# One more wait on GpSimd: a step's row gathers begin when the rows of the step before have landed

## The chip, the cores and the metric

The kernel runs on one core of a Trainium2 chip. The metric is the time of one execution on the device in microseconds (us). One execution was also taken by the hardware profiler, which records every instruction of the five engines and the DMA packets; its times count from the first instruction of the span. The engines are called PE (TensorE, with PEld for its weight loads), DVE (VectorE), ACT (ScalarE), POOL (GpSimd) and SP (SyncE).

## What is computed

The reference runs two graph networks over one graph of 12,500 nodes and 412,500 edges, the edges sorted by their destination node, with a residual and a layer norm after each. The core of it:

```python
# first network: two convolutions
norm = dis[r] * ew * dis[c]
msg  = (x @ W.T)[r] * norm[:, None]
out  = segment_sum(msg, c) + b
# second network: edge encoder, then two steps of
ce  = concatenate([e, n[senders], n[receivers]])
e   = e + ln(mlp(ce))
agg = segment_sum(e, receivers)
n   = n + ln(mlp(concatenate([n, agg])))
```

`x[r]` and `n[senders]` are gathers: for every edge one row of a node table is fetched, by an index that is different for each edge and in no order.

## The kernel before

**Passes.** The edges are cut into 3,224 tiles of 128. Eight tiles (1,024 edges) are one step, and 403 steps are one edge pass. `edge_loop` is called four times, one pass after the other: g1 (first convolution together with the edge encoder; tiles named `g_...`, table `xs_d`, 16 floats a row), g2 (second convolution, table `ys_d`, 16 floats a row), and s0 and s1 (the two message steps of the second network, tiles named `s_...`, table `ta_d`, 64 floats a row). Between the passes stand short node phases.

**A step on the engines.** Each engine has a program of its own that `drive` writes out: eleven steps unrolled, then a loop over eight steps, then the rest. A line such as `if stage(j, L_GA)` says how many steps an engine lags behind the index `j`. Engines meet only at semaphores: `done(eng, sem, j, off)` waits until another engine has finished step `j - off`, and `landed(eng, sems, n, i, b, off)` until the `n` transfers of step `j - off` have landed.

**The gathers.** In a step GpSimd (the program `pool`) issues eight indirect DMAs (line 720), one for each tile, each fetching 128 rows into one of eight rotating buffers `gt[k]`. They count on the semaphores `s_g[k]`, one for each buffer, which rows of the program call `e_g0` to `e_g7`. The indices stand in `ix`, which SP loads for four steps at once. Before the change GpSimd waits at the head of a step for the indices (`e_ix`) and, for the buffer to be free, for work of eight steps ago: `v_msg` (`e_vmsg`) in g1 and g2, `p_pre` (`e_ppre`) in s0 and s1.

**Who uses the rows.** In g1 and g2 DVE multiplies the rows of a step with the edge weights (line 749), PE sums them by destination with one-hot matrices (line 863) and ACT copies the sums out (line 793). In s0 and s1 PE transposes the rows of a step into PSUM (line 842), adds the receivers' part (line 848) and the edges' own (line 851), and the rest of the edge network follows on ACT, PE and DVE. Both uses begin with `landed(eng, s_g, G, ...)` for that step. SP loads the next indices after the same kind of wait.

Of the kernel before, what the change touches and what calls it, by code (L numbers as in the profile page):

```python
# [13 lines left out]
G = 8  # L14
# [41 lines left out]
def build(nc, a, out):  # L56
    ctx = ExitStack()
    with ctx:
# [5 lines left out]
        def mark(name):  # L64
            return Mark(ctx.enter_context(nc.semaphore(name)))
# [503 lines left out]
        def drive(eng, step, tail):  # L569

            for j in range(11):
                step(j, j // 8, j % 8)
            with eng.Fori(1, (NIST - 3) // 8) as i:
                for b in range(3, 11):
                    step(i * 8 + b, i, b)
            for j in range(NIST, NIST + tail):
                step(j, j // 8, j % 8)
# [5 lines left out]
        def stage(j, off):  # L583

            return not isinstance(j, int) or 0 <= j - off < NIST

        def done(eng, sem, j, off):

            v = j - (off - 1)
            if not isinstance(v, int) or v > 0:  # L590
                eng.wait_ge(sem.sem, v + sem.base)

        def landed(eng, sems, n, i, b, off):

            d = len(sems)
            gen = i * (8 // d) + (b - off) // d
            if not isinstance(gen, int) or gen >= 0:
                m = sems[(b - off) % d]
                eng.wait_ge(m.sem, (gen + 1) * (16 * n) + m.base)

        def settle(eng, sem):

            eng.sem_inc(sem, 1)
# [3 lines left out]
        def onehot(eng, P, columns, j):  # L607
# [12 lines left out]
        s_ix, s_g, s_z, s_so, s_ro, s_dl = [[mark(f"e_{n}{b}") for b in range(m)]  # L620
                                            for n, m in (("ix", 2), ("g", 8), ("z", 8), ("so", 2), ("ro", 2), ("dl", 2))]

        def edge_loop(tag, FG, table, seg_d, mlp=None, attr=False, expand=False, zsrc=None, zw=None, zout=None, ew2=None):


            L_GA = 2 if expand else 3
# [4 lines left out]
            with ExitStack() as c:  # L631
# [76 lines left out]
                def pool(eng):  # L708
                    def step(j, i, b):
                        if stage(j, L_GA):  # L710
                            k, r, h = (b - L_GA) % 8, (b - L_GA) % 4, (b - L_GA) // 4 % 2
                            if r == 0 or isinstance(j, int):
                                eng.wait_ge(s_ix[h].sem, (i + (b - L_GA) // 8 + 1) * 16 + s_ix[h].base)
                            if expand:
                                done(eng, p_pre, j, L_GA + 8)
                            if ew2 is not None:
                                done(eng, v_msg, j, L_GA + 8)
                            settle(eng, s_m[1])
                            for s in range(G):
                                eng.indirect_dma_start(out=gt[k][:, s, :], out_offset=None, in_=table[:, :],  # L720
                                                       in_offset=bass.IndirectOffsetOnAxis(ap=ix[h][:, r * G + s:r * G + s + 1], axis=0),
                                                       ).then_inc(s_g[k].sem, 16)
                    drive(eng, step, L_GA)
# [680 lines left out]
```

## Time and profile before

| | before |
|---|---|
| median of 3 runs (lowest to highest) | 18429.03 us (18409.03 to 18438.31) |
| the profiled execution, its own time | 18413.02 us |
| its span, first to last instruction | 18411.2 us |
| busy: POOL | 13009.8 us (71%) |
| busy: PE, PEld | 10881.9 us (59%), 8681.0 us (47%) |
| busy: DVE, ACT | 7868.2 us (43%), 3026.4 us (16%) |
| moved by DMA over the span | 85 GB/s |

Busy is the time in which an engine runs instructions of its own; semaphore waits, branches and the issuing of plain DMAs don't count. An indirect DMA does count on POOL, for the time in which POOL makes it, not for the time in which the rows travel.

### The profile page before, as it was taken

Reading aid. Unit: us, or ns where it says so; the run is one execution under the profiler, and the core shown is the slowest. Engines: PE = TensorE matmul, PEld = TensorE weight load, DVE = VectorE, ACT = ScalarE, POOL = GpSimd, SP = SyncE. Lnnn points to the kernel's source line nnn. Section 1 sums busy time; section 2 is a strip of 40 time slices with the busy share of each in tenths; the row PEclk is TensorE's granted clock in tenths of the full one; section 3 lists DMA queues with packets and bytes.
Section 4 is the critical chain, followed back from the end, with each engine's and each line's share of the span. In section 5 each row is a group of like instructions: output and inputs, shape, how many; then the busy total and the mean of one; then the engine's idle time right before and its main releaser. Section 6 shows DMA issues by size and latency. Waiting matters only on the chain. (4 is left out here: it accounts for less than half of the span.)

```text
span 18411.2 us, 256036 instructions
## 1 busy us (share of the span) xinstructions
PE 10881.9 (59%) x61970; PEld 8681.0 (47%) x61970; DVE 7868.2 (43%) x22504; ACT 3026.4 (16%) x5247; POOL 13009.8 (71%) x13518
## 2 busy tenths in 40 slices
PE   0566666665233333333387777777766666677767
PEld 0454555454233333333255555555545555555555
DVE  2444444444111111111145555555555555555543
ACT  0233333332000000000021111111121111111111
POOL 2677777777677777777547777777757777777772
PEclk9766666666555555555568888888877888877775
DMA  1222222222111111111135555555535445445440
GB/s 60 62 70 68 70 68 70 68 71 68 21 14 14 14 13 14 14 14 14 12 101 156 155 155 156 155 155 154 157 79 130 130 129 133 129 130 132 129 120 13
DMA packets 2031268, 1570.78 MB, mean 85 GB/s; under 512 B 1340117, under 2 KB 1497177, under 8 KB 2029449
## 3 DMA queue, kind: packets, MB, share of 16 engines
q10 hardware_dynamic: 932082, 898.84, 15.1%
q0 software_dynamic: 446304, 295.04, 11.2%
q1 hardware_dynamic: 652511, 373.44, 7.4%
q14 instruction: 319, 2.61, 0.1%
q8 instruction: 52, 0.85, 0.0%
HBM read 961.50 MB, written 604.22 MB: 85 GB/s over the span
## 5 line engine op out<-in xcount | busy, mean ns | idle before, releaser
L720 POOL DMA_INDIRECT s_gt<-ta_d,s_ix x6448 | 6215.7, 964 | 2329.0 <-issue 1945.3
L863 PE MATMUL psw<-g_R,g_P 128*128 128x80 f32 (+1 forms) x12896 | 2611.5, 366 | 2942.3 <-DVE g_R L749 2614.2
L863 PEld LDWEIGHTS psw<-g_R,g_P 128*128 128x128 f32 x12896 | 2508.3, 298 | 3381.9 <-issue 3381.9
L720 POOL DMA_INDIRECT g_gt<-ys_d,g_ix x3224 | 3057.2, 948 | 1042.6 <-issue 982.7
L720 POOL DMA_INDIRECT g_gt<-xs_d,g_ix x3224 | 3054.7, 947 | 1020.5 <-issue 982.2
L749 DVE TENSOR_TENSOR g_R<-g_gt,ew 128x128 f32<-128x128 f32 x806 | 248.6, 308 | 4576.5 <-DMA g_gt<-ys_d,g_ix 3442.7
L863 PEld LDWEIGHTS psw<-s_R,s_P 128*128 128x128 f32 x12896 | 1744.9, 209 | 606.7 <-issue 601.6
L842 PE MATMUL ps<-ident,s_gt 128*128 128x128 f32 x3224 | 705.7, 358 | 2138.8 <-DMA s_gt<-ta_d,s_ix 2138.0
L863 PE MATMUL psw<-s_R,s_P 128*128 128x64 f32 x12896 | 1655.8, 286 | 12.8 <-DVE s_R L762 8.6
L842 PEld LDWEIGHTS ps<-ident,s_gt 128*128 128x128 f32 x3224 | 454.2, 177 | 2369.7 <-issue 1445.5
L848 PE MATMUL ps<-s_Pt,s_Bw 128*64 128x128 f32 x12896 | 1362.8, 380 | 0.0
L851 PE MATMUL ps<-s_z,zw 128*128 128x512 f32 x1612 | 1289.9, 892 | 0.0
L851 PE MATMUL ps<-g_z,e_w 16*128 16x512 f32 x806 | 545.6, 763 | 1231.6 <-DMA g_z<-in_attr_t 1231.6
L848 PEld LDWEIGHTS ps<-s_Pt,s_Bw 128*64 128x64 f32 x12896 | 1074.5, 195 | 207.9 <-issue 207.9
L793 ACT ACTIVATE g_sg<-psw 128x640 f32<-128x640 f32 (+1 forms) x806 | 395.2, 490 | 4680.2 <-PE psw L863 4680.2
L608 DVE TENSOR_TENSOR g_P<-ps,dlT 128x1024 f32<-128x1024 f32 x806 | 982.8, 1219 | 396.0 <-PE psw L863 385.7
L608 DVE TENSOR_TENSOR s_P<-psw,dlT 128x1024 f32<-128x1024 f32 x806 | 980.8, 1217 | 213.6 <-PE psw L863 212.5
L779 ACT ACTIVATE s_sq<-ps 128x512 f32<-128x512 f32 x806 | 481.2, 597 | 2871.7 <-issue 1889.5
L788 ACT ACTIVATE s_hT<-ps 128x512 f32<-128x512 f32 x806 | 480.7, 596 | 2837.0 <-PE ps L851 2809.4
L831 PE MATMUL ps<-e_w,s_hT 128*128 128x128 f32 x6448 | 917.3, 288 | 3.1 <-ACT s_hT L788 3.1
L754 DVE TENSOR_REDUCE s_ss<-s_sq 128x8 f32<-128x512 f32 x806 | 547.0, 679 | 854.9 <-ACT s_sq L779 815.9
L734 DVE SCALAR_TENSOR_TENSOR s_rT<-ps,gct,s_z 128x512 f32<-128x512 f32 x403 | 302.3, 750 | 1269.6 <-DMA e_d<-s_rT 1263.2
(289 smaller groups left out, 13160.1 us busy)
## 6 DMA issues: line engine op xcount, KB each, us to landing
s_dl<-dl_d SPq DMA_DIRECT2D x404, 512.0 KB
seg_d<-s_sg ACTq DMA_DIRECT2D x806, 256.0 KB
seg_d<-g_sg ACTq DMA_DIRECT2D x403, 320.0 KB
z_d<-g_rT ACTq DMA_DIRECT2D x403, 256.0 KB
s_z<-z_d ACTq DMA_DIRECT2D x403, 256.0 KB
s_Bw<-tb_d ACTq DMA_DIRECT2D x3224, 32.0 KB
s_Bw<-tb_d SPq DMA_DIRECT2D x3224, 32.0 KB
s_gt<-ta_d,s_ix POOLq DMA_INDIRECT x6448
```

Of the source, the lines that this page charges most:

```text
L608: return eng.tensor_tensor(P[:, :, :], bc(columns.rearrange("p (o e) -> p o e", o=1), [128, G, 128]), bc(dlT[:, bass.ds(j * G, G)].rearran ...
L720: eng.indirect_dma_start(out=gt[k][:, s, :], out_offset=None, in_=table[:, :], in_offset=bass.IndirectOffsetOnAxis(ap=ix[h][:, r * G + s:r ...
L734: eng.scalar_tensor_tensor(out=rT[k][:, :], in0=ps[5][:, :], scalar=gct[1][:, 0:1], in1=zt[kz][:, :], op0=ALU.mult, op1=ALU.add).then_inc( ...
L754: eng.reduce_sum(ss[:, :], sq[k][:, :, :], axis=AX.X)
L779: eng.activation(sq[k][:, :, :].rearrange("p s f -> p (s f)"), ps[2 + k][:, :], ACT.Square).then_inc(a_sq.sem, 1)
L788: eng.activation(hT[k][:, :], ps[k][:, :], ACT.Silu).then_inc(a_h.sem, 1)
L793: eng.activation(sg[k][:, :].rearrange("p (t f) -> p t f", t=G), psw[:, 0:G * SP_].rearrange("p (t f) -> p t f", t=G)[:, :, 0:FS], ACT.Cop ...
L831: eng.matmul(ps[2 + k][:, 128 * q:128 * q + 128], hT[k][:, 128 * q:128 * q + 128], mlp[0][:, :], start=q == 0, stop=False, skip_group_chec ...
L842: eng.matmul(ps[k][:, 128 * q:128 * q + 128], rows[:, 128 * q:128 * q + 128], ident[:, :], start=q == 0, stop=False, is_transpose=True, sk ...
L848: eng.matmul(ps[k][half:half + 64, 128 * q:128 * q + 128], Bw[(b - L_PRE) % 4][:, t, :], Pt[k][:, 128 * t:128 * t + 128], start=False, sto ...
L851: eng.matmul(ps[k][:, :], (e_w0 if attr else zw)[:, :], zt[(b - L_PRE) % DZ][:, :], start=not expand, stop=True, skip_group_check=True).th ...
L863: last = eng.matmul(psw[:, SP_ * t:SP_ * t + FS], P[k][:, s, :], R[k][:, s, :], start=True, stop=True)
```

## The change

One line is added to `pool`. Ahead of a step's eight gathers GpSimd now also waits until all eight gathers of the step before have landed.

```diff
                             if ew2 is not None:
                                 done(eng, v_msg, j, L_GA + 8)
+                            landed(eng, s_g, G, i, b, L_GA + 1)
                             settle(eng, s_m[1])
                             for s in range(G):
                                 eng.indirect_dma_start(out=gt[k][:, s, :], ...
```

On POOL, in the loop of s0, a step was one gather that carries the waits and seven more (`x7`); `L591` is arithmetic on a register that a wait compares with:

```order
L720 DMA s0_gt2<-ta_d,s0_ix0 128x64 [waits e_ppre]
L720 DMA s0_gt2<-ta_d,s0_ix0 128x64 x7
L591 REGISTER_ALU
L720 DMA s0_gt3<-ta_d,s0_ix0 128x64 [waits e_ppre]
L720 DMA s0_gt3<-ta_d,s0_ix0 128x64 x7
```

The same place on POOL after the change (the lines below the added one count one higher):

```order
L721 DMA s0_gt2<-ta_d,s0_ix0 128x64 [waits e_ppre,e_g1]
L721 DMA s0_gt2<-ta_d,s0_ix0 128x64 x7
L591 REGISTER_ALU
L721 DMA s0_gt3<-ta_d,s0_ix0 128x64 [waits e_ppre,e_g2]
L721 DMA s0_gt3<-ta_d,s0_ix0 128x64 x7
```

The step that fills buffer 2 now waits for `e_g1`, the landing of buffer 1, and the step that fills buffer 3 for `e_g2`. The other seven gathers of a step stand behind the first one in POOL's program and wait with it.

In the loop of g1, POOL's rows before were:

```order
L591 ISA [waits e_ix0]
L720 DMA g1_gt0<-xs_d,g1_ix0 128x16 [waits e_vmsg]
L720 DMA g1_gt0<-xs_d,g1_ix0 128x16 x7
L591 REGISTER_ALU
L720 DMA g1_gt1<-xs_d,g1_ix0 128x16 [waits e_vmsg]
```

After the change the same place on POOL reads:

```order
L591 ISA [waits e_ix0]
L599 REGISTER_ALU [waits e_vmsg]
L721 DMA g1_gt0<-xs_d,g1_ix0 128x16 [waits e_g7]
L721 DMA g1_gt0<-xs_d,g1_ix0 128x16 x7
L591 REGISTER_ALU
L599 REGISTER_ALU [waits e_vmsg]
L721 DMA g1_gt1<-xs_d,g1_ix0 128x16 [waits e_g0]
```

Beside the wait for the landing (`e_g7`, `e_g0`) some steps get a register instruction of line 599 ahead of the gathers, which takes over the older wait. On the other engines no instruction is added, removed or moved.

## Rows read from the trace of the kernel before

**Rows 1.** Costliest groups: line, engine, count | busy us, mean ns | idle before, releaser.

```profile
L720 POOL DMA_INDIRECT s_gt<-ta_d,s_ix x6448 | 6215.7, 964 | 2329.0 <-issue 1945.3
...
L720 POOL DMA_INDIRECT g_gt<-xs_d,g_ix x3224 | 3054.7, 947 | 1020.5 <-issue 982.2
L720 POOL DMA_INDIRECT g_gt<-ys_d,g_ix x3224 | 3057.2, 948 | 1042.6 <-issue 982.7
```

**Rows 2.** The four passes: window, busy us by engine (count), PE clock, DMA share, GB/s.

```profile
504.00:4544.00 4040.00, 2575.87 (x12473) 2051.88 (x12473) 1965.42 (x6434) 1255.50 (x2012) 3054.70 (x3224) 0.68 0.26 69
4862.00:8905.00 4043.00, 1435.06 (x6434) 1402.49 (x6434) 590.81 (x805) 111.36 (x402) 3057.22 (x3224) 0.50 0.12 14
9389.00:13488.00 4099.00, 3089.82 (x20462) 2385.26 (x20462) 2427.05 (x6817) 715.64 (x1204) 3114.73 (x3224) 0.82 0.57 155
13812.00:17898.00 4086.00, 2890.05 (x18862) 2217.91 (x18862) 2188.78 (x6433) 710.72 (x1204) 3101.00 (x3224) 0.80 0.50 130
```

**Rows 3.** Line 720: who waited for the gathers, us in all, times.

```profile
  DVE g_R L749: 4575.7, 796
  PE ps L842: 2138.0, 703
```

**Rows 4.** g1, timeline: start, duration, engine, line; a step's eighth gather, then its user.

```profile
3008.07 0.94 POOL L720 DMA_INDIRECT g_gt<-xs_d,g_ix  x1 [0.30 <-issue]
...
3010.58 0.31 DVE L749 TENSOR_TENSOR g_R<-g_gt,ew 128x128 f32<-128x128 f32 x1 [3.11 <-DMA g_gt<-xs_d,g_ix]
```

**Rows 5.** g2, timeline: a step's eighth gather, then its user.

```profile
8891.20 0.94 POOL L720 DMA_INDIRECT g_gt<-ys_d,g_ix  x1 [0.30 <-issue]
...
8893.55 0.29 DVE L749 TENSOR_TENSOR g_R<-g_gt,ew 128x128 f32<-128x128 f32 x1 [8.58 <-DMA g_gt<-ys_d,g_ix]
```

**Rows 6.** s0, timeline: the eighth gathers of four successive steps, each with its user.

```profile
11004.78 0.94 POOL L720 DMA_INDIRECT s_gt<-ta_d,s_ix  x1 [0.30 <-issue]
...
11007.81 0.69 PE L842 MATMUL ps<-ident,s_gt 128*128 128x128 f32 x4 [1.85 <-DMA s_gt<-ta_d,s_ix]
...
11014.99 0.94 POOL L720 DMA_INDIRECT s_gt<-ta_d,s_ix  x1 [0.30 <-issue]
...
11017.90 0.66 PE L842 MATMUL ps<-ident,s_gt 128*128 128x128 f32 x4 [2.41 <-DMA s_gt<-ta_d,s_ix]
...
11024.98 0.94 POOL L720 DMA_INDIRECT s_gt<-ta_d,s_ix  x1 [0.30 <-issue]
...
11028.23 0.68 PE L842 MATMUL ps<-ident,s_gt 128*128 128x128 f32 x4 [2.59 <-DMA s_gt<-ta_d,s_ix]
...
11035.34 0.94 POOL L720 DMA_INDIRECT s_gt<-ta_d,s_ix  x1 [0.30 <-issue]
...
11039.27 1.09 PE L842 MATMUL ps<-ident,s_gt 128*128 128x128 f32 x4 [3.34 <-DMA s_gt<-ta_d,s_ix]
```

**Rows 7.** s1, timeline: the same for four steps, and DVE's line 741.

```profile
15503.48 1.22 POOL L720 DMA_INDIRECT s_gt<-ta_d,s_ix  x1 [0.30 <-issue]
15503.84 0.74 DVE L741 TENSOR_SCALAR s_Pt<-s_dl,iop 128x1024 f32<-128x1024 bf16 x1
...
15506.87 1.09 PE L842 MATMUL ps<-ident,s_gt 128*128 128x128 f32 x4 [5.07 <-DMA s_gt<-ta_d,s_ix]
...
15513.74 0.94 POOL L720 DMA_INDIRECT s_gt<-ta_d,s_ix  x1 [0.30 <-issue]
...
15516.78 0.71 PE L842 MATMUL ps<-ident,s_gt 128*128 128x128 f32 x4 [2.57 <-DMA s_gt<-ta_d,s_ix]
...
15524.00 0.94 POOL L720 DMA_INDIRECT s_gt<-ta_d,s_ix  x1 [0.30 <-issue]
...
15528.38 1.12 PE L842 MATMUL ps<-ident,s_gt 128*128 128x128 f32 x4 [4.29 <-DMA s_gt<-ta_d,s_ix]
...
15533.98 1.04 POOL L720 DMA_INDIRECT s_gt<-ta_d,s_ix  x1 [0.30 <-issue]
...
15536.83 0.66 PE L842 MATMUL ps<-ident,s_gt 128*128 128x128 f32 x4
```

## Prediction

> **What bounds the kernel now.** First the costliest groups [rows 1]. GpSimd's gathers, line 720, take 3054.7 + 3057.2 + 6215.7 = 12,328 us, and in front of them POOL idles 982 + 983 + 1945 = 3,910 us with "issue" as the cause: nothing that the profile shows holds it. Together that is 16,238 us of an execution of 18,413 us. The reader is to see that almost no idle time before a gather is put down to another engine: within a pass POOL goes from one gather to the next. A single row shows how [rows 4]: 0.94 us for the gather, and 0.30 us of idle ahead of it, so one gather every 1.25 us and, with eight in a step, 10 us for a step.
>
> Next the passes by windows [rows 2]. 403 steps take about 4,040 us in g1 and in g2, 4,099 in s0 and 4,086 in s1, that is 10.02, 10.03, 10.17 and 10.14 us a step, the same cadence in all four, although PE, DVE and ACT have quite different work in them. No other engine is near its limit: PE, the next, is busy 3,090 / 403 = 7.7 us of a step in s0. Last, who waits for the gathers [rows 3]: DVE's line 749 in g1 and g2 for 4,576 us in all, PE's line 842 in s0 and s1 for 2,138. So the users wait for rows, GpSimd waits for no one, and a microsecond put between two steps of GpSimd moves everything behind it by a microsecond. The chain that ended last is of little use here, as its rows lie in the last node phase.
>
> **What the change adds.** It takes nothing away. It puts 402 waits into each pass (the first step has no step before it), 1,608 in all. Behind the waiting instruction in POOL's queue stand only the gathers of that step and of those after it; in the passes GpSimd does nothing else. For these gathers DVE or PE waits in turn, and SP, which loads the next indices after landings. The register instruction that some steps get beside the wait runs while the rows are on their way, which below takes at least 1.4 us; I cost it at nothing.
>
> The wait is never over when POOL comes to it. POOL is done with making a gather's transfers long before the rows arrive, so the boundary between two steps, now 0.30 us, becomes the time from the end of the eighth gather on POOL until its rows have landed and a waiting engine has seen it. The trace of before has this time, as DVE and PE wait for the same landing. The eighths in the rows were found by counting in eights from the first gather of the pass.
>
> In g1 and g2: the eighth gather that starts at 3008.07 ends at 3009.01, and DVE starts at 3010.58, 1.57 us later [rows 4]. In g2 it is 8892.14 to 8893.55, 1.41 us [rows 5]. I take 1.5. The boundary grows by 1.5 - 0.3 = 1.2 us, and 804 boundaries make **965 us**.
>
> In s0 and s1 a row is four times as long, and the DMA engines are busy half of the time (0.57 and 0.50, against 0.26 and 0.12 [rows 2]). In s0 four successive steps take 2.09, 1.97, 2.31 and 2.99 us from the end of the eighth gather to PE's start, mean 2.34 [rows 6]. In s1 it is 2.17, 2.10, 3.44 and at most 1.81 (there PE was not waiting for the rows), mean 2.38 [rows 7]. I take 2.36. The boundary grows by 2.06 us, and 804 boundaries make **1,656 us**.
>
> The sum is 965 + 1,656 = 2,621 us. Against the profiled execution's own 18,413 us (2 us over its span) it gives 21,034; the median of the three runs is 16 us higher, so 21,050 us, 14.2% over the time before.
>
> **What is not in a row, and its bounds.** How long POOL takes from a landing to its next gather. DVE's and PE's starts, which I used, already hold their own reaction, so it may be nothing more; at the other end the whole 0.30 us between two gathers comes again behind the wait, 1,608 x 0.30 = 482 us. I take nothing, since that 0.30 is spent with the next gather already queued, as it will be here.
>
> How the landing itself moves. A step grows to about 12.2 us in s0 and s1, and the loads and stores that lie beside the eighth gather will be others. At best the landing there is as fast as in g2, 1.41 us; at worst each step is like the slow ones in the rows, 2.99 and 3.44. The first gives 965 + 804 x 1.11 = 1,857 us, the second 965 + 402 x (2.69 + 3.14) = 3,309 us. I take the mean of the rows because what loads the DMA queues is set off by the same landings as before.
>
> How long a gather takes. Some are at 1.22 or 1.04 instead of 0.94 us; the one shown runs beside DVE's line 741 [rows 7]. In all, the gathers of s0 and s1 stand 6215.7 - 6448 x 0.94 = 155 us over that floor. If the meeting falls into the new wait, those 155 us come back; if it hits one gather of every step by 0.28 us, it is 806 x 0.28 = 226 us, 71 more than now. Both are small and I leave it as it is.
>
> Two sentences of the Trainium skill bear on this. Its page "DMA: Bandwidth & Descriptors", section "Anatomy of one DMA — SWDGE (gpsimd) path", puts the fixed cost of such a DMA at about 2.0 us, nearly all of it waiting until the last byte is confirmed as landed, which is a rule against waiting for each step. As an estimate from that page, 2.0 us behind every eighth gather would give 1,608 x 1.7 = 2,734 us; the trace has less where little else moves (1.41 and 1.57) and more where much does, so I stay with the rows.
>
> What the rows feed is not late twice. PE's 7.7 us and DVE's 2,427 / 403 = 6.0 us fit into a step of 12.2 us, and the buffers are eight deep.
>
> **Rivals.**
> (1) *The queues empty out.* With steps a fifth longer, s0 and s1 move the same bytes in more time, and landings fall to g2's 1.41 us. For it: slow landings occur only where the DMA share is high. Against it: traffic comes in bursts after each landing, not evenly. Time: 18,429 + 1,857 = 20,290.
> (2) *The eighth gather meets a burst in every step.* As POOL now starts from the landing, its place against the loads and stores is fixed, and it may be the bad one. For it: landings of 2.99 and 3.44 us already occur. Against it: POOL's place was nearly fixed before too, and only some of the steps were slow. Time: 18,429 + 3,309 = 21,740.
> (3) *TensorE becomes the bound in s0 and s1.* It waits longer in each step, and its clock may be granted lower: in g2 it was 0.50 (1.2 GHz) throughout. PE's 7.7 us at 0.82 would be 7.7 x 0.82 / 0.50 = 12.6 us in s0, over the 12.2 of a step; s1's 7.2 us at 0.80 would be 11.5, under it. Against it: an engine so busy was not held at that clock in any of these passes. Price 403 x 0.4 = 161 us: 21,210.
> (4) *The wait costs nothing*, as the rows have landed when POOL comes to it, or POOL was not the bound. That needs a landing within 0.30 us of the gather's end; the quickest row has 1.41. Time: 18,430.
> (5) *Faster:* with fewer transfers on the way, POOL makes its gathers quicker. At most all fall to 0.94 us, 155 us in s0 and s1 and 25 in g1 and g2 (12,328 - 12,896 x 0.94 = 206 us at most), 18,220. It decides only if a boundary grows by less than 206 / 1,608 = 0.13 us, and the rows have at least 1.1.
>
> **Numbers.** The forecast, 20,700 to 21,450 us with rival (3) inside it, 0.68; rival (1), below that, 0.13; rival (2) or POOL's own 0.30 us on top, above it, 0.17; (4) and (5) 0.01 each. The range is 20,500 to 21,800: it holds the forecast, half of what lies around rival (1), and rival (2), some 0.86 or a little less. A change of 0.2%, 37 us, is what a measurement of this kernel can tell. Faster 0.01, same 0.01, slower 0.98.
>
> **What would show it.** In the profile after, the gathers' mean durations stay at 0.95 to 0.97 us, and one in eight has an idle time ahead of it that is put down to the DMA of the gathers: 1.4 to 1.6 us in g1 and g2, about 2.3 on average in s0 and s1, roughly 1,600 times. A step takes 11.2 us in the first two passes and 12.2 in the last two, the node phases between take what they took, and DVE's and PE's waits for rows grow. The forecast is wrong if POOL's boundary is well over the users' waits above, if the landings in s0 and s1 move away from 2.4 us, or if something other than POOL paces one of the passes.

## The result: slower by a fifth, more than predicted

| | before | after |
|---|---|---|
| median (lowest to highest) of 8 runs each | 18419.55 us (18399.32 to 18440.45) | 22146.83 us (22111.72 to 22181.34) |
| span of the profiled execution | 18411.2 us | 22163.3 us |
| busy: POOL | 13009.8 us (71%) | 12975.8 us (59%) |

The ratio is 1.2023, with a 95% interval of 1.201 to 1.2036: 3,727 us were added. The prediction had the right direction and the right place, but 2,621 us; 22,147 lies above its range.

The costliest groups of the profile after (line, engine, count | busy us, mean ns | idle before, releasers), which answer to [rows 1]:

```profile
L721 POOL DMA_INDIRECT s_gt<-ta_d,s_ix x6448 | 6209.9, 963 | 4362.3 <-issue 3216.2
...
L721 POOL DMA_INDIRECT g_gt<-xs_d,g_ix x3224 | 3041.9, 944 | 1981.8 <-issue 1613.2
L721 POOL DMA_INDIRECT g_gt<-ys_d,g_ix x3224 | 3041.7, 943 | 1833.5 <-issue 1368.5
```

The gathers themselves take 12,293.5 us, 34 less than before. The idle time in front of them rose from 4,392.1 us to 4362.3 + 1981.8 + 1833.5 = 8,177.6. That is 3,785.5 more, and less the 34 it is the 3,752 us by which the span grew. So the whole loss stands in front of GpSimd's gathers: 961 us in g1, 791 in g2, 2,033 in s0 and s1 together.

The four passes after (window, busy us by engine with counts, PE clock, DMA share, GB/s), against [rows 2]:

```profile
504.00:5491.00 4987.00, 2803.20 (x12473) 2233.95 (x12473) 2014.33 (x6432) 1266.21 (x2012) 3041.94 (x3224) 0.61 0.21 56
5812.00:10628.00 4816.00, 1434.73 (x6432) 1401.99 (x6432) 587.17 (x804) 111.57 (x402) 3041.65 (x3224) 0.50 0.10 11
11116.00:16166.00 5050.00, 3289.75 (x20462) 2528.12 (x20462) 2440.97 (x6819) 719.10 (x1204) 3093.04 (x3224) 0.77 0.46 126
16490.00:21649.00 5159.00, 3141.41 (x18862) 2381.12 (x18862) 2184.83 (x6432) 719.25 (x1204) 3116.91 (x3224) 0.76 0.39 103
```

Divided by 403, a step takes 12.4, 12.0, 12.5 and 12.8 us; 11.2 was predicted for the first two passes and 12.2 for the last two. The four windows sum to 20,012 us against 16,268, so the time outside the passes is the same within 10 us. PE is busy 3289.75 / 403 = 8.2 us of a 12.5 us step in s0: it is not the bound, although its clock fell from 0.82 to 0.77.

Now one boundary between two steps in g2, timeline of after (start, duration, engine, line, [idle before <- releaser]): the eighth gather, its user, the first gather of the next step, and that step's fourth. It answers to [rows 5].

```profile
7004.10 0.94 POOL L721 DMA_INDIRECT g_gt<-ys_d,g_ix  x1 [0.30 <-issue]
...
7006.51 0.29 DVE L750 TENSOR_TENSOR g_R<-g_gt,ew 128x128 f32<-128x128 f32 x1 [10.34 <-DMA g_gt<-ys_d,g_ix]
...
7007.17 0.94 POOL L721 DMA_INDIRECT g_gt<-ys_d,g_ix  x1 [2.12 <-DMA g_gt<-ys_d,g_ix]
...
7010.92 0.95 POOL L721 DMA_INDIRECT g_gt<-ys_d,g_ix  x1 [0.30 <-DMA g_gt<-ys_d,g_ix]
```

The gather ends at 7005.04. DVE starts 1.47 us later, close to the 1.41 us that the prediction read from before. POOL's next gather does not start then, but 0.66 us after DVE. The same place in s0, against [rows 6]:

```profile
12044.42 0.94 POOL L721 DMA_INDIRECT s_gt<-ta_d,s_ix  x1 [0.31 <-issue]
...
12047.47 1.09 PE L843 MATMUL ps<-ident,s_gt 128*128 128x128 f32 x4 [4.91 <-DMA s_gt<-ta_d,s_ix]
...
12048.10 0.95 POOL L721 DMA_INDIRECT s_gt<-ta_d,s_ix  x1 [2.73 <-issue]
```

PE starts 2.11 us after the eighth gather's end, POOL 0.63 us after PE. Counted over all 402 boundaries of each pass, from the records of the transfers (means in us, from the end of the eighth gather on POOL):

| | g1 | g2 | s0 | s1 |
|---|---|---|---|---|
| user's start, before | 1.58 | 1.52 | 2.27 | 2.49 |
| last landing, after | 1.83 | 1.41 | 1.87 | 2.07 |
| user's start, after | 1.94 | 1.52 | 1.97 | 2.18 |
| POOL's next gather, after | 2.60 | 2.17 | 2.63 | 2.84 |

POOL's next gather stands 0.76 us (the usual value; the mean is 0.77) behind the last landing in every pass; DVE stands 0.11 behind it, PE 0.10 in the mean (0.04 to 0.14).

The releaser's label does not find this. All 1,608 boundaries have about the same 0.76 us behind the landing, yet 1,155 of them are put down to "issue", as the one in s0 above, and 447 to the DMA, as the one in g2; and the gather at 7010.92, in the middle of a step with the usual 0.30 us ahead of it, is put down to a landing. The reason is where the wait stands. The section on the change shows it with the gather of line 721, but in the records it stands on an instruction ahead of the gather, at all but 12 boundaries the counting instruction of `settle` (line 603). Line 603 on POOL's queue (duration in ns, shortest/median/longest), before and after:

```profile
L603 POOLq EVENT_SEMAPHORE  x1612: 17/17/43, 503.3 to 17870.2; - x180
L603 POOLq EVENT_SEMAPHORE  x1612: 17/8090/12027, 503.3 to 21637.7; - x180
```

With the change it lasts 8.09 us in the median: its record begins in the middle of the step before and ends with the landing. Where it begins so early, in exactly those 1,155 boundaries, the wait is put down to the gather that starts next after that, and the stall itself gets "issue". Who reads only the releasers would look for the loss in the wrong place.

There is a second, rarer stall. Timeline of after in g2, the first two gathers of a step:

```profile
6074.07 0.94 POOL L721 DMA_INDIRECT g_gt<-ys_d,g_ix  x1 [2.18 <-issue]
6076.13 0.94 POOL L721 DMA_INDIRECT g_gt<-ys_d,g_ix  x1 [1.11 <-issue]
```

In one step of eight, always the one that fills buffer 6, the second gather, too, has 1.11 us of idle ahead of it instead of 0.30. That is 0.81 us (in s0 sometimes a little less), 49 times a pass, 156 us in all.

### The profile page after: what moved, and what is told of

Same layout as the page of the kernel before. It is cut to its first block and busy times, and to the rows that moved or that the text cites. A ratio compares the mean times of both kernels' runs of the same rounds, so it can differ in the third digit from the quotient of the medians.

```text
span 22163.3 us, 256489 instructions
## 1 busy us (share of the span) xinstructions
PE 11564.2 (52%) x61970; PEld 9171.6 (41%) x61970; DVE 7922.6 (36%) x22504; ACT 3049.6 (14%) x5247; POOL 12975.8 (59%) x13518
## 3 DMA queue, kind: packets, MB, share of 16 engines
q10 hardware_dynamic: 932082, 898.84, 12.5%
## 5 line engine op out<-in xcount | busy, mean ns | idle before, releaser
L721 POOL DMA_INDIRECT s_gt<-ta_d,s_ix x6448 | 6209.9, 963 | 4362.3 <-issue 3216.2
L864 PE MATMUL psw<-g_R,g_P 128*128 128x80 f32 (+1 forms) x12896 | 2707.9, 376 | 4016.1 <-DVE g_R L750 3389.7
L864 PEld LDWEIGHTS psw<-g_R,g_P 128*128 128x128 f32 x12896 | 2601.4, 308 | 4482.6 <-issue 4482.6
L721 POOL DMA_INDIRECT g_gt<-xs_d,g_ix x3224 | 3041.9, 944 | 1981.8 <-issue 1613.2
L721 POOL DMA_INDIRECT g_gt<-ys_d,g_ix x3224 | 3041.7, 943 | 1833.5 <-issue 1368.5
L843 PE MATMUL ps<-ident,s_gt 128*128 128x128 f32 x3224 | 855.5, 418 | 3790.2 <-DMA s_gt<-ta_d,s_ix 3790.2
L843 PEld LDWEIGHTS ps<-ident,s_gt 128*128 128x128 f32 x3224 | 553.8, 209 | 4017.9 <-issue 2563.4
L849 PE MATMUL ps<-s_Pt,s_Bw 128*64 128x128 f32 x12896 | 1591.2, 427 | 0.0
L852 PE MATMUL ps<-s_z,zw 128*128 128x512 f32 x1612 | 1435.6, 987 | 0.0
L849 PEld LDWEIGHTS ps<-s_Pt,s_Bw 128*64 128x64 f32 x12896 | 1268.6, 224 | 260.3 <-issue 249.0
L742 DVE TENSOR_SCALAR s_Pt<-s_dl,iop 128x1024 f32<-128x1024 bf16 x806 | 644.7, 800 | 909.2 <-PE ps L852 770.0
L852 PEld LDWEIGHTS ps<-g_z,e_w 16*128 16x128 f32 x806 | 189.7, 250 | 1716.9 <-DMA g_z<-in_attr_t 1669.4
```

What stands on the lines that cost most here:

```text
L742: eng.tensor_scalar(Pt[t % 2][:, :], dl[h][:, t % 2 * G * 128:(t % 2 + 1) * G * 128], iop[:, 0:1], None, ALU.is_equal).then_inc(v_pt.sem, 1)
L843: eng.matmul(ps[k][:, 128 * q:128 * q + 128], rows[:, 128 * q:128 * q + 128], ident[:, :], start=q == 0, stop=False, is_transpose=True, sk ...
L849: eng.matmul(ps[k][half:half + 64, 128 * q:128 * q + 128], Bw[(b - L_PRE) % 4][:, t, :], Pt[k][:, 128 * t:128 * t + 128], start=False, sto ...
L852: eng.matmul(ps[k][:, :], (e_w0 if attr else zw)[:, :], zt[(b - L_PRE) % DZ][:, :], start=not expand, stop=True, skip_group_check=True).th ...
L864: last = eng.matmul(psw[:, SP_ * t:SP_ * t + FS], P[k][:, s, :], R[k][:, s, :], start=True, stop=True)
```

## The experiments

The first four were compared with the kernel before on one chip (18440.24 us there), the last two on another occasion (18412.04 us).

**One step later.** The same line waits for the step before the preceding one, so it is executed as often but is over when POOL comes to it.

```diff
-                            landed(eng, s_g, G, i, b, L_GA + 1)
+                            landed(eng, s_g, G, i, b, L_GA + 2)
```

> GpSimd waits for the rows of the step before last instead of the last one; every instruction of the change stays. Theory R (restart): the trace after the change shows 0.75 us on GpSimd between the landing of a step's rows and its next gather, so a boundary costs landing time plus restart, but only where POOL comes to the wait before the landing. Here the rows landed some 8 us earlier: no stall, about 18,420 us, within 40 us. Rival I (instructions): the wait and its register arithmetic cost their 0.7 us at the head of a step wherever they stand, 1,608 x 0.73 = 1,170 us: 19,590 us. Rival L (landings alone, as the prediction had it): 18,420 us too.

Measured: 18442.16 us, ratio 1.0001 [0.9992, 1.0011]. The added instructions themselves cost nothing: the idle time is that of [rows 1], within 20 us in each group.

```profile
L721 POOL DMA_INDIRECT s_gt<-ta_d,s_ix x6448 | 6242.8, 968 | 2310.8 <-issue 1795.7
...
L721 POOL DMA_INDIRECT g_gt<-ys_d,g_ix x3224 | 3063.1, 950 | 1042.0 <-issue 860.0
L721 POOL DMA_INDIRECT g_gt<-xs_d,g_ix x3224 | 3060.7, 949 | 1020.3 <-issue 870.3
```

So the loss comes from waits that are not over, not from their presence.

**One gather ahead of the wait.** The wait for the preceding step stands behind the first gather of a step. POOL then comes to it 1.25 us later.

```diff
-                            landed(eng, s_g, G, i, b, L_GA + 1)
                             settle(eng, s_m[1])
                             for s in range(G):
+                                if s == 1:
+                                    landed(eng, s_g, G, i, b, L_GA + 1)
+                                    settle(eng, s_m[1])
                                 eng.indirect_dma_start(out=gt[k][:, s, :], ...
```

> The wait for the rows of the step before stands behind the first of a step's eight gathers instead of ahead of it, with one more counting instruction on GpSimd. The first gather (0.94 us and the 0.30 us ahead of it) now runs while the rows land. Theory R: each boundary loses 1.25 us of its stall; with the landings of the trace after the change what is left is 1,617 us in all (420 in g1, 249 in g2, 433 in s0, 516 in s1), up to 158 us more if the second stall of each loop turn stays: 20,040 to 20,200 us. Rival L (no restart, only the landing is waited for): 506 us are left, 18,930 us. Rival I: 1,608 x 0.73 = 1,170 us plus what is left of the landings, about 19,700 to 20,100 us.

Measured: 20185.42 us, ratio 1.0949 [1.0931, 1.0968]. The row in g2 tells why:

```profile
6998.62 0.94 POOL L723 DMA_INDIRECT g_gt<-ys_d,g_ix  x1 [0.30 <-issue]
6999.82 0.29 DVE L752 TENSOR_TENSOR g_R<-g_gt,ew 128x128 f32<-128x128 f32 x1 [9.15 <-DMA g_gt<-ys_d,g_ix]
7000.48 0.94 POOL L723 DMA_INDIRECT g_gt<-ys_d,g_ix  x1 [0.92 <-DMA g_gt<-ys_d,g_ix]
```

The gather at 6998.62 is the first of its step and ends at 6999.56; the rows of the step before are there at DVE's start, 6999.82, only 0.26 us later. If POOL started with DVE, its idle time would be no longer than the usual 0.30. It is 0.92, again 0.66 behind DVE: 2.17 - 1.25. The theory without a restart, 18,930 us, falls. Rival I comes near by its number (up to 20,100 us), but its premise, that the instructions cost their 0.7 us wherever they stand, fell with the run before.

**Two gathers ahead of the wait.** The same with `if s == 2:`.

> The same wait behind the second of the eight gathers: 2.5 us of GpSimd's work run while the rows land. Theory R: landing (1.4 to 2.1 us) plus 0.76 us of restart is hidden in nearly all steps; left are 161 us, nearly all in s1, so 18,580 us, up to 18,740 with the second stall of each loop turn. Rival L: 58 us left, 18,480 us. Rival I: the instructions cost 1,170 us wherever they stand, 19,590 us.

Measured: 18650.97 us, ratio 1.0119 [1.01, 1.0137]. In g1 and g2 the loss is gone, since 2.17 - 2.50 is below zero; what is left stands in s0 and s1, where landings scatter (2537.4 us of idle against 2310.8 with the wait one step later). The rivals' 18,480 and 19,590 us fall.

```profile
L723 POOL DMA_INDIRECT s_gt<-ta_d,s_ix x6448 | 6236.6, 967 | 2537.4 <-issue 1887.6
...
L723 POOL DMA_INDIRECT g_gt<-ys_d,g_ix x3224 | 3063.7, 950 | 1042.0 <-issue 860.3
L723 POOL DMA_INDIRECT g_gt<-xs_d,g_ix x3224 | 3061.4, 950 | 1024.5 <-issue 872.0
```

**Earlier stores in g1.** Only in g1 did the landing itself get later, 1.58 to 1.94 us by DVE's start. ACT stores two results of each step there (lines 809 and 817, 320 and 256 KB). Timeline of after, a step with these stores beside the eighth gather, and one without (ACTq is ACT's queue):

```profile
3000.79 0.34 ACTq L809 DMA_DIRECT2D seg_d<-g_sg  x1
3000.99 0.94 POOL L721 DMA_INDIRECT g_gt<-xs_d,g_ix  x1 [0.30 <-issue]
3001.36 0.34 ACTq L817 DMA_DIRECT2D z_d<-g_rT  x1
...
3004.02 0.29 DVE L750 TENSOR_TENSOR g_R<-g_gt,ew 128x128 f32<-128x128 f32 x1 [6.47 <-DMA g_gt<-xs_d,g_ix]
...
3025.92 0.94 POOL L721 DMA_INDIRECT g_gt<-xs_d,g_ix  x1 [0.31 <-issue]
...
3028.44 0.29 DVE L750 TENSOR_TENSOR g_R<-g_gt,ew 128x128 f32<-128x128 f32 x1 [5.94 <-DMA g_gt<-xs_d,g_ix]
```

From the gather's end to DVE it is 2.09 us with the stores and 1.58 without. All of g1 shows the same: where one of these stores was issued between 1 us ahead of the eighth gather's start and 0.5 us behind its end (283 boundaries), the rows landed 2.01 us after that end in the mean, in the other 119 boundaries 1.41. The experiment keeps the change and issues the two stores of g1 at an earlier place of ACT's step.

```diff
+                    def stores(j, b):
...
+                        if attr:
+                            stores(j, b)
                         if stage(j, L_SEG):
...
-                        if stage(j, L_ST):
-                        ...
-                        if stage(j, L_DONE) and zout is not None:
-                        ...
+                        if not attr:
+                            stores(j, b)
```

> The changed kernel, with ACT's two stores of a step in g1 (sums and edge rows, 320 and 256 KB) issued ahead of the copy of the next sums instead of behind it, so that they no longer start beside the eighth gather. Theory C (contention): the stores make the landings of g1 late, 2.0 to 2.2 us in the steps where a store is issued beside the eighth gather and 1.4 to 1.5 in the others; with the stores away g1 lands like g2, its boundary falls from 2.60 to about 2.2 us, 402 x 0.4 = 170 us less: 21,980 us. Rival: the landings of g1 are late for its own gathers' sake, or the stores meet another gather just as badly: 22,150 us.

Measured: 21924.47 us, ratio 1.1894 [1.1873, 1.1914], 222 us under the change. The stores now stand three and four gathers ahead of the eighth:

```profile
3005.52 0.34 ACTq L776 DMA_DIRECT2D seg_d<-g_sg  x1
...
3006.19 0.34 ACTq L784 DMA_DIRECT2D z_d<-g_rT  x1
...
3009.61 0.94 POOL L721 DMA_INDIRECT g_gt<-xs_d,g_ix  x1 [0.30 <-issue]
3012.01 0.29 DVE L750 TENSOR_TENSOR g_R<-g_gt,ew 128x128 f32<-128x128 f32 x1 [5.83 <-DMA g_gt<-xs_d,g_ix]
```

DVE starts 1.46 us after the eighth gather's end, and the idle time of g1 falls from 1981.8 to 1809.8 us, close to g2's. Not all of these 172 us are the stores' part. In g2, where the stores stayed in their place, DVE's start is at 1.46 to 1.47 us in all four runs of this occasion, against 1.51 to 1.52 in the traces of before, of the change and of the other occasion: about 20 us a pass. So some 150 us are the stores' part. The other passes, where nothing was changed, have 20 us less idle time (g2) and 29 less (s0 and s1).

**Without the loop.** POOL's program is written out for all 403 steps, so that the wait compares with constants; it waits for the indices once in four steps, as the loop does. The landing wait stays where the change puts it, ahead of the semaphore increment in `settle`.

```diff
-                            if r == 0 or isinstance(j, int):
+                            if r == 0:
...
-                    drive(eng, step, L_GA)
+                    for j in range(NIST + L_GA):
+                        step(j, j // 8, j % 8)
```

> A control: the changed kernel with GpSimd's program of the four passes written out step by step (no loop, no registers), the landing wait where the change has it, ahead of the counting instruction and so apart from the gather. Theory R: boundaries as in the changed kernel, 22,150 us; if the second stall of each loop turn (0.81 us, 49 times in a pass, 158 us in all) belongs to the loop, 21,990 us. If the restart were register arithmetic of the loop (rival G), the restart would go with the registers: 0.5 us or more less at each boundary, 21,350 us or below.

Measured: 22199.87 us, ratio 1.2051 [1.203, 1.2071]. Neither the loop nor the registers make the restart, nor the second stall, which stays as it was (49 times a pass, in the same steps).

```profile
7020.88 0.94 POOL L721 DMA_INDIRECT g_gt<-ys_d,g_ix  x1 [0.30 <-issue]
7023.34 0.29 DVE L751 TENSOR_TENSOR g_R<-g_gt,ew 128x128 f32<-128x128 f32 x1 [10.49 <-DMA g_gt<-ys_d,g_ix]
7023.99 0.94 POOL L721 DMA_INDIRECT g_gt<-ys_d,g_ix  x1 [2.17 <-issue]
```

**The wait on the gather itself.** As the one before, with two lines exchanged: the increment goes first, and the first gather carries the wait.

```diff
-                            landed(eng, s_g, G, i, b, L_GA + 1)
                             settle(eng, s_m[1])
+                            landed(eng, s_g, G, i, b, L_GA + 1)
```

> The same written-out program, with the landing wait behind the counting instruction, so that the first gather of a step itself carries it. Theory D (the restart is the way of a gather through GpSimd's sequencer, which a wait standing on an instruction ahead of it holds back, and which is over already when the gather itself waits): in the trace the first gather of line 945, which carries its own wait, seems to start some 0.27 us after its landing, an estimate from the landing records; then 0.49 us less at each of 1,608 boundaries, 790 us below the control: 21,200 us. Rival Q (GpSimd's cores need the 0.76 us after any stall): no difference to the control.

Measured: 21195.39 us, ratio 1.1513 [1.1494, 1.1532]: 1,004 us less than with the two lines in the other order. At the boundary in g2 POOL now follows DVE by 0.14 us instead of 0.65:

```profile
7008.54 0.94 POOL L721 DMA_INDIRECT g_gt<-ys_d,g_ix  x1 [0.30 <-issue]
7010.97 0.29 DVE L751 TENSOR_TENSOR g_R<-g_gt,ew 128x128 f32<-128x128 f32 x1 [9.88 <-DMA g_gt<-ys_d,g_ix]
7011.11 0.96 POOL L721 DMA_INDIRECT g_gt<-ys_d,g_ix  x1 [1.63 <-DMA g_gt<-ys_d,g_ix]
```

From the landing to POOL's start it is 0.26 us at every boundary, where the run before has 0.76 at most of them and 0.79 in the mean. The counting instruction no longer waits for a landing:

```profile
L603 POOLq EVENT_SEMAPHORE  x1612: 17/17/43, 505.0 to 20630.8; - x180
```

The label follows: line 721 by what ended its idle time (us in all, times) has every boundary at the DMA.

```profile
  issue: 3438.3, 11281
  DMA s_gt<-ta_d,s_ix: 1792.2, 804
  DMA g_gt<-xs_d,g_ix: 773.0, 402
  DMA g_gt<-ys_d,g_ix: 667.5, 402
```

The second stall is absent in this kernel. Between the two traces the idle time in front of the gathers falls by 1,101 us. The boundaries are 0.53 x 1,608, some 850 us, the second stall 157, quicker landings 48, and the wait at the head of s0 41; the gathers themselves take 69 us longer (12,377 against 12,308 us). So about 1,000 us of the change's cost come from where the wait stands.

## Why the prediction was wrong

**What held.** GpSimd is the bound in all four passes. The wait is never over when POOL comes to it. The added instructions are free (the wait one step later: ratio 1.0001). The gathers take as long as before (943 to 963 ns). The node phases take what they took, and the users' waits grew, as line 721 by who waited for it (us in all, times) shows against [rows 3]:

```profile
  DVE g_R L750: 6442.7, 806
  PE ps L843: 3790.2, 806
```

DVE and PE now wait for the rows in all 806 steps of their two passes, not in 796 and 703. No other engine became the bound, so rivals 3 to 5 fell.

**The step that failed** is "How long POOL takes from a landing to its next gather. ... I take nothing, since that 0.30 is spent with the next gather already queued, as it will be here." POOL's next gather stands 0.66 us behind the user in each of the four passes. That is 1,608 x 0.66 = 1,061 us, where nothing was taken and the upper bound was 482. It is the first of the signs that the prediction named for being wrong: POOL's boundary well over the users' waits. The bound was of the wrong kind: 0.30 us is what POOL shows between two gathers when it waits for nothing, and says nothing of a start after a stall.

What failed in it is "already queued". With the wait on an instruction ahead of the gather, the gather started 0.76 us after the landing; with the wait on the gather itself, 0.26. The counting instruction is not what takes the time: in the change's trace its count is there 0.04 us after the landing, and the gather starts 0.72 us after that. The counts also show what was queued. In the kernel with the wait on the gather, the count of the *following* step, which stands behind all eight gathers, has been made at 352 of the 403 steps of each pass by the time the first of those gathers starts: GpSimd's queue had taken the waiting gather and the seven behind it. In the change's trace that is so at none, and the record of the counting instruction stays open until the landing. The reading that fits both is that the gathers behind a waiting instruction are taken up only when its wait ends. What GpSimd does in the 0.72 us no record here shows.

The Trainium skill's page "Perfetto Trace Analysis", section "DMA Instruction — SWDGE (GPSIMD)", has a GpSimd DMA decoded and pushed into its wait queue while its semaphores are still open, with the making of descriptors after that. The traces agree for the gather that carries its wait (0.14 us behind DVE), and the gather behind another waiting instruction had no such start (0.65).

The trace of before held the sign. At the head of each pass POOL waits for the indices with the same two lines, and the first gather there starts 0.78 to 0.80 us after the landing of the indices. The first gather of line 944 in each node phase (945 after the change), which carries its wait itself, starts 0.27 us after. The prediction asked only DVE and PE how long after a landing an engine starts.

**The sizes of the landings.** By the users' starts in the table, g1 and g2 grew by 402 x (1.94 + 1.52 - 2 x 0.305) = 1,146 us, predicted 965; s0 and s1 by 402 x (1.97 + 2.18 - 2 x 0.305) = 1,423, predicted 1,656. In g1 the stores beside the eighth gather made the difference (shown: some 150 us when moved). In s0 and s1 the users started sooner, 2.27 to 1.97 and 2.49 to 2.18: the direction of rival 1 (queues empty out), but a third of the way to its 1.41 us. Of these 0.30 us the landings themselves make 0.23 and 0.17; the rest is PE, which before was at times not waiting for the rows and started up to 3.6 us behind their landing, so that its starts overstated the landings. What made the landings quicker was not tried. Rival 2, a burst at each boundary, was borne out in g1 alone, and by 0.37 us.

**The balance.** 1,061 us of restart, 156 us of the second stall, 181 us more in g1 and g2 and 233 less in s0 and s1 make 1,165 us over the 2,621 predicted: 3,786 us, against 3,785.5 of idle time by the rows. The kernel with the wait on the gather is nearly the kernel that the prediction had in mind: 21,195 against 21,050 us. That it comes so near is partly luck: its boundaries in g1 and g2 cost 230 us more than predicted and those in s0 and s1 109 us less.

The estimate from the Trainium skill's page "DMA: Bandwidth & Descriptors" (section "Anatomy of one DMA — SWDGE (gpsimd) path"), 2,734 us from a fixed 2.0 us, lay 113 us nearer, but not for its reason: in g2 the rows were there 1.41 us after the gather's end, and what made the boundary 2.17 us was POOL's own start.

No kernel tried is faster than the one before: GpSimd never stalled at a boundary there, and each version only gives back a part of the new stall.

## What to carry to other kernels

A wait that is put on a busy engine costs the time until the event, and on top of it that engine's own restart; read the restart from a place in the trace where that same engine has already waited for a DMA, with the wait placed in the same way, not from another engine's reaction. Put a wait on the instruction that needs it, with nothing between the two, where the program lets you: here exchanging two lines was worth 0.50 us a time. And a wait that reaches two gathers further back cost 1.2% instead of 20%, one that reaches a whole step further nothing: how late the wait stands decides, not whether it is there.

## What the runs showed of the hardware that was not expected

- GpSimd started a gather 0.76 us after a landing when an instruction ahead of it carried the wait, and 0.26 us when the gather carried it; DVE needed 0.11 us and PE 0.04 to 0.14.
- In one step of eight the second gather had 1.11 us of idle ahead of it instead of 0.30, with and without the loop (49 times a pass, in the step that fills buffer 6), in the kernels whose gathers stand behind a stalled instruction. With one gather ahead of the wait it showed at the gather behind the wait, as 2.46 us in place of 0.92:

```profile
7054.97 0.94 POOL L723 DMA_INDIRECT g_gt<-ys_d,g_ix  x1 [2.46 <-issue]
```

It was absent where the wait was over in time or stood on the gather. Its cause stays open.
- Stores of 320 and 256 KB issued beside a gather of 128 rows of 64 bytes made it land 2.01 instead of 1.41 us after its end on POOL, in the mean of 283 and 119 boundaries of g1.
